# First projections of three batches moved from a phase ahead of the attention steps into them

**Trace summary.** The page is one execution under the profiler, slowest core; times in us unless marked ns, Lnnn a source line. Parts: engine busy times, 40 slices in busy tenths (PEclk is TensorE's granted clock), DMA queues, the critical chain, the costliest instruction groups (busy, mean ns, idle before and its releaser), DMA issues.

```text
span 1750.2 us, 31157 instructions
## 1 busy us (share of the span) xinstructions
PE 1570.1 (90%) x12796; PEld 783.0 (45%) x12796; DVE 1218.0 (70%) x2573; ACT 952.0 (54%) x1146; POOL 248.2 (14%) x282
## 2 busy tenths in 40 slices
PE   3504999999999999999999999999999999999996
PEld 1303444444444444544444444555455555555534
DVE  3301978887788877888877886677767756775731
ACT  1300066666566665566655667545655655555563
POOL 2300997500100001100010000110000000000001
PEclk8655599999999999999999999999999989999998
DMA  8612113100010000100001000011001000000000
GB/s 153 233 67 82 48 51 97 63 27 26 13 63 27 23 19 24 61 20 22 19 24 53 34 28 32 31 62 41 36 23 47 37 33 28 33 35 25 9 2 12
DMA packets 32286, 77.03 MB, mean 44 GB/s; under 512 B 4769, under 2 KB 16305, under 8 KB 27617
## 3 DMA queue, kind: packets, MB, share of 16 engines
q1 hardware_dynamic: 29360, 65.08, 11.0%
q0 software_dynamic: 2784, 9.96, 1.8%
HBM read 55.10 MB, written 20.01 MB: 43 GB/s over the span
## 4 chain that ended last, share of the span: by engine, by line
PE 70%; DVE 17%; SPq 6%; ACT 4%; issue 3%; DMA 1%; POOL 0%; POOLq 0%; DVEq 0%; ACTq 0%
PE PS L586 19%; PE PS L617 18%; PE PS L564 10%; DVE MX L793 9%; PE PS L547 8%; PE PS L659 4%; PE PS L600 3%; PE PS L665 3%; ACT WORK L700 3%; PE PS L670 2%; SPq L892 2%; DVE MXB L793 2%; DVE WORK L335 2%; SPq L1008 1%; DVE STATS L324 1%
## 5 line engine op out<-in xcount | busy, mean ns | idle before, releaser
L700 ACT ACTIVATE WORK<-PS 128x1024 f32<-128x1024 f32 (+3 forms) x896 | 787.1, 931 | 543.4 <-PE PS L547 360.1
L793 DVE TENSOR_REDUCE MX<-PS 128x1 f32<-128x512 f32 x1024 | 643.0, 683 | 195.6 <-PE PS L547 140.0
L617 PE MATMUL PS<-KA,QA 50*128 50x512 f32 (+3 forms) x1792 | 590.9, 469 | 25.0 <-DVE MX L793 11.4
L793 DVE TENSOR_REDUCE MXB<-PS 128x1 f32<-128x512 f32 (+3 forms) x768 | 387.5, 551 | 158.0 <-PE PS L547 100.4
L617 PEld LDWEIGHTS PS<-KA,QA 50*128 50x128 f32 x1792 | 263.1, 191 | 428.4 <-issue 199.2
L586 PE MATMUL PS<-WORK,V 128*9 128x512 f32 (+3 forms) x3584 | 433.9, 556 | 0.1
L564 PE MATMUL PS<-QA,KA 50*128 50x512 f32 (+3 forms) x1792 | 339.9, 421 | 17.7 <-ACT WORK L700 17.2
L564 PEld LDWEIGHTS PS<-QA,KA 50*128 50x128 f32 x1792 | 166.3, 188 | 94.9 <-ACT WORK L700 52.0
L864 POOL TENSOR_TENSOR RS<-VE,HALF 128x4 f32<-128x4 f32 x24 | 24.4, 1017 | 1100.5 <-DVE VE L331 1100.5
L547 PE MATMUL PS<-MASK,HALVES 64*128 64x128 bf16 x2048 | 178.2, 223 | 0.0
L547 PE MATMUL PS<-DIST,HALVES 64*128 64x128 bf16 x2048 | 170.4, 226 | 0.0
(11 more groups left out here) (81 smaller groups left out, 710.8 us busy)
## 6 DMA issues: line engine op xcount, KB each, us to landing
QA<-qs SPq DMA_DIRECT2D x128, 128.0 KB
KA<-ks SPq DMA_DIRECT2D x64, 256.0 KB
qs<-SPL SPq DMA_DIRECT2D x16, 512.0 KB, 2.7
ks<-SPL SPq DMA_DIRECT2D x16, 512.0 KB, 3.7
WORK<-in_up_w POOLq DMA_DIRECT2D x9, 512.0 KB, 4.0
WORK<-in_down_w POOLq DMA_DIRECT2D x9, 512.0 KB, 6.0
X<-in_x SPq DMA_DIRECT2D x4, 512.0 KB, 7.0
QA<-MT SPq DMA_DIRECT2D x128, 8.0 KB, 1.8
```

The lines of the kernel that those rows point to most:

```text
L617: mm = pe.matmul(bank_[:, 0:width], QA[rows, g, pair, qt * P:(qt + 1) * P], KA[rows, g, pair, half * CH:half * CH + width], start=True, st ...
L700: nc.scalar.activation(PR[:, t % 2, 2 * pair:2 * pair + 2, lo:CH], score_banks(n)[:, :, lo:CH], ACT.Exp).then_inc(A.exp_done, 1)
L793: nc.vector.tensor_reduce(to, bank_[:, 0:width], AX_X, ALU.max).then_inc(free, 1)
```

**Timings so far.**

| what | before |
|---|---|
| median of 3 runs | 1751.51 us (1747.87 to 1757.97) |
| profiled execution, its own time | 1752.07 us |
| its span | 1750.2 us |
| TensorE busy | 1570.1 us (90%) |
| VectorE busy | 1218.0 us (70%) |
| ScalarE busy | 952.0 us (54%) |
| GpSimd busy | 248.2 us (14%) |
| GpSimd, butterfly line L943 | 127.3 us, 158 instructions, 832 ns each |
| busy in 276 to 321 us (45 us) | TensorE 44.50, VectorE 39.12, ScalarE 30.15, GpSimd 35.01 |
| busy in 100 to 131 us (31 us) | none of the four; DMA share 0.13, 54 GB/s |
| granted clock, 131 to 175 / 175 to 230 / 230 to 270 us | 0.50 / 0.54 / 1.00 |

**Computes.**

```python
x = x + attn_a(layernorm(x))   # q, k, v by one weight; ALiBi bias; softmax over all keys
x = x + ffn(layernorm(x))      # W_exp, 9 butterfly stages, gelu, 9 butterfly stages, W_con
x = x + attn_b(layernorm(x))   # q, k, v by a latent of 64 and an up weight; rotation; causal
x = x + ffn(layernorm(x))
```

**Change tried.** The `begin_...` functions, their semaphores and the barrier go. The first projections become side items of a stage -1: `start` (statistics), `norm`, `normed`, `query` (0 and 1), `value`, `store`. Those of batch 0 stand ahead of the maxima of unit 0; the other six chunks follow at steps 1, 10, 19, 28, 37 and 46. On SyncE, unit 0 is loaded after the stores of batch 0, then the rows of batches 1 to 3 (`fetch 0`), units 1 to 3, and the weights of later stages (`fetch 1`). The fold becomes side items in unit 1. GpSimd runs four butterfly stages ahead and one after each `start` and `query` of the other chunks; before, it ran all 18 after the barrier in one row. COS and SIN hold buffers of these projections first and are loaded after them. In the last batch of the second layer the chunk items are placed closer together and earlier.

```diff
+            def begin(self):
+                c = [(-1, 0, j) for j in range(NC)]
+                ahead = [("start", x) for x in c] + [("norm", x, 0) for x in c] + [("normed", x, 0) for x in c]
+                for x in c:
+                    ahead += [("query", x, 0), ("query", x, 1), ("value", x)]
+                for x in c:
+                    ahead += [("store", x, 0), ("store", x, 1)]
+                ahead += [("load", 0), ("fetch", 0), ("load", 1), ("load", 2), ("load", 3), ("fetch", 1)]
+                self.early[-1] = ahead + self.early[-1]
+                self.batch_stored = {}
+                for n in range(NC, NC * B):
+                    c = (-1, *divmod(n, NC))
+                    t = 1 + 9 * (n - NC)
+                    self.late[t] += [("start", c)]
+                    self.late[t + 5] += [("norm", c, 0)]
+                    self.late[t + 6] += [("normed", c, 0)]
+                    self.late[t + 8] += [("query", c, 0)]
+                    self.late[t + 9] += [("query", c, 1)]
+                    self.late[t + 10] += [("value", c)]
+                    self.late[t + 12] += [("store", c, 0)]
+                    self.late[t + 13] += [("store", c, 1)]
...
-                self.late[self.first[3]] += [("widen", 0), ("widen", 1)]
+                self.late[self.first[4] - 4] += [("widen", 0), ("widen", 1)]
+                self.late[self.first[1]] += [("fold_in",)]
+                self.late[self.first[1] + 2] += [("fold", 0)]
+                self.late[self.first[1] + 3] += [("fold", 1)]
+                for u in range(G, len(self.units)):
+                    self.late[max(self.first[u - G + 1] - 1, self.batch_stored[1] + 2)] += [("load", u)]
...
+                if (stage, b) == (1, B - 1):
+                    t -= 2 * j
+                    for i, item in enumerate([("attended", c), ("project_out", c), ("norm", c, 0), ("normed", c, 0)]):
+                        self.late[t + i] += [item]
+                    self.late[t + 4] += [("expand", c, n) for n in range(HC)]
+                    self.late[t + 5] += [("contract", c)]
+                    self.late[t + 6] += [("output", c)]
+                    return
...
+                elif kind == "query":                        # ScalarE
+                    qk = item[2]
+                    if b:
+                        act.wait_ge(A.first_stored[b - 1], 64)
+                    if b > 1 or b and j:
+                        before = divmod(NC * b + j - 1, NC)
+                        act.wait_ge(A.low_done, A.low[(-1, *before), qk] + 1)
+                    for dst in (First.q32[First.of(b, j)][qk], SPL[:, j, qk, 0, :]):
+                        s = nc.scalar.activation(dst, bank_, ACT.Identity, bias=BQK[:, qk:qk + 1],
...
+                if kind == "fetch" and item[1] == 1:         # GpSimd
+                    widen(4)
+                if kind == "widen" and item[1] == 0:
+                    widen(2 * STAGES)
...
+                if stage < 0 and b and kind != "norm":
+                    widen(1)
...
-            begin_pe(pe)
-            begin(pe)
```

More of the change, by code:

```diff
@@ L1 @@
+import itertools
 from contextlib import ExitStack
@@ L145, in build, with of @@
         class First:
-            xn = [work(10 * j) for j in range(2)]
-            xt = [work(10 * j + 1) for j in range(2)]
-            q32 = [[work(10 * j + 2 + qk) for qk in range(2)] for j in range(2)]
+            xn = [work(0), work(4), COS[:, 0:CH]]
+            xt = [work(1), work(5), COS[:, CH:T]]
+            q32 = [[work(2), work(3)], [work(6), work(7)], [SIN[:, 0:CH], SIN[:, CH:T]]]
+            def of(b, j):
+                return 2 if b else j
         ROT = WDNT
-        DOWN = O[:, 0:3 * 8, :].rearrange("p (k j) c -> p k j c", k=3)
+        DOWN = O[:, KT:KT + 3 * 8, :].rearrange("p (k j) c -> p k j c", k=3)
         at = 8 * CH
@@ L244, in by_head @@
             return bank_.rearrange("p (t h d) -> p t h d", t=CT, h=H)
[L246 to L319, removed]
@@ L337, in normalize @@
             return s
[L339 to L361, removed]
         def store(sp, layer, b, j, qk, stored):
@@ L405, in build @@
             low_done = sem("low_done")
+            first_stored = sems("first_stored", B)
             stored = sems("stored", B)
-            BANKLESS = ("norm", "store", "output")
+            BANKLESS = ("start", "norm", "store", "output", "load", "fetch", "fold_in", "rotation")
             LOADS = 8
@@ L423, in __init__ @@
                 self.maxima()
-                for layer in range(2):
+                self.begin()
+                for stage in range(2):
                     for b in range(B):
                         for j in range(NC):
-                            self.chunk(layer, b, j)
-                self.late[self.first[3]] += [("widen", 0), ("widen", 1)]
+                            self.chunk(stage, b, j)
+                self.late[self.first[4] - 4] += [("widen", 0), ("widen", 1)]
[4 more added lines that the diff above has]
+                    self.late[max(self.first[u - G + 1] - 1, self.batch_stored[1] + 2)] += [("load", u)]
                 self.count()
@@ L491, in chunk @@
                 self.late[t + 7] += [("contract", c)]
-                if layer == 1:
+                if stage == 1:
                     self.late[t + 8] += [("output", c)]
@@ L521, in count @@
[L521 to L524, removed]
-                    if item[0] == "norm" and item[2] == 0:
-                        self.fed[item[1]] = len(self.fed)
-                    if item[0] == "norm":
-                        of = ("project_out", item[1]) if item[2] == 0 else ("contract", item[1])
-                        assert self.number[of] == n
+                            kind, c = item[0], item[-1] if len(item) == 2 else item[1] if len(item) > 2 else None
@@ new lines, in count @@
+                            if kind in ("start", "project_out") or kind == "contract" and c[0] == 0:
+                                self.number[item] = n
+                                n += 1
+                            elif kind == "norm":
+                                self.number[item] = len(norms)
+                                norms.append(item)
+                                if item[2] == 0 and c[0] >= 0:
+                                    self.fed[c] = len(self.fed)
+                            elif kind == "attended" and c[0] == 0:
+                                self.biased[c] = len(self.biased)
+                            elif kind == "turn" and item[3] == 1:
+                                self.number[item] = len(turns)
+                                turns.append(item)
@@ new lines, in count, with all_items @@
+                            if kind == "query" or kind == "turn" and item[3] == 1:
+                                self.low[c, item[2]] = len(self.low)
+                for item in norms:
+                    c = item[1]
+                    of = ("start", c) if c[0] < 0 else ("project_out", c) if item[2] == 0 else ("contract", c)
+                    assert self.number[of] == self.number[item]
+            def all_items(self):
+                return [x for t in range(-1, len(self.late) - 1) for x in self.items(t)]
@@ L632, in side @@
                     mm = turn(bank_, lambda t: OT[:, i, t * P:(t + 1) * P])
+                elif kind == "fold":
+                    pe.wait_ge(fold, 4)
+                    for k_ in (range(2), range(2, 3))[item[1]]:
+                        for j in range(D // (2 * DH)):
+                            if k_ < 2:
+                                kinds = slice(2 * k_, 2 * k_ + 2)
+                                to = bank_[:, 2 * k_ * P:2 * (k_ + 1) * P].rearrange("p (k d h) -> p k h d", k=2, h=H)
+                            else:
+                                kinds = slice(4, 5)
+                                to = bank_[:, 0:P].rearrange("p (k h d) -> p k h d", k=1, h=H)
+                            mm = pe.matmul(to[:, :, 2 * j:2 * j + 2, :], DOWN[:, k_, j, :], BD[:, kinds, :, :],
+                                           start=True, stop=True)
                 elif kind == "widen":
@@ L642, in side @@
                     c = item[1]
-                    layer, b, j = c
+                    stage, b, j = c
+                    xn = First.xn[First.of(b, j)] if stage < 0 else Buffers.xn[j]
+                    xt = First.xt[First.of(b, j)] if stage < 0 else Buffers.xt[j]
                     if kind == "attended":
                         for g in range(G):
-                            A.wait_used(pe, "out", G * (B * layer + b) + g, j)
+                            A.wait_used(pe, "out", G * (B * stage + b) + g, j)
                         mm = turn(bank_, lambda t: O[:, b * KT + j * CT + t, :])
@@ L667, in side @@
                                                WDN[:, n, :], start=(n == 0), stop=(n == HC - 1))
+                    elif kind == "query":
+                        A.wait_used(pe, "normed", c, 0)
```

(168 more changed lines are left out.)

126 lines of the change are left out of this document (40 added, 86 removed).

**Predicted.** The prediction took TensorE as the limit in the steps and SyncE's queue, fold and unit 0's maxima as the chain before them. Sum: 1751.5 - 91 + 30 + 12 - 8 = about 1694 us, range 1668 to 1724.

**After the run.** Faster: a run takes 1.1% less time than it did.

| what | before | after |
|---|---|---|
| median | 1750.16 us (4 runs) | 1732.21 us (4 runs, 1730.38 to 1736.84) |
| ratio, 95% interval | | 0.9894 [0.9856, 0.9931] |
| profiled execution, its own time | 1752.07 us | 1736.84 us |
| its span | 1750.2 us | 1735.0 us |
| first scores (step 0) | 217.3 us | 154.6 us |

The change makes the kernel 1.1% faster. The end of a unit is read from the start of its second copy of the attention output (ScalarE, OT<-PS, L739 before and L704 after). Step 0 comes 62.7 us earlier, and 13.3 us of that are left at the end of unit 3. From there to the end the two traces take 1333.0 and 1331.1 us. Units 20, 24 and 28 take from 52 to 57 us from trace to trace: in those of 57 the granted clock fell to 0.5 for some 13.7 us at their start, in those of 52 it did not. So whole times scatter, and the experiments are read at step 0 and at the end of unit 3 too.

What follows compares the result with a forecast made beforehand.

Steps and rivals of the forecast that it cites:

- Step 0: Start of the first scores, behind SyncE's in-order queue: expected near 126 us, 91 us earlier than before.
- The steps: Main part after the first scores, TensorE having no room: 30 us for moved work plus 12 us for waits given back.
- Six chunks: Later projections moved among the attention steps: 25 us of TensorE time by their two largest rows.
- The fold: Work moved into unit 1: about 5 us at full clock, since 10.4 was taken at the low one.
- The wait behind GpSimd: VectorE waiting on GpSimd's power behind a butterfly stage: 12 us together with ScalarE's query evictions delaying exponentials.
- The tail: End of the kernel: last batch's first chunk no longer stands in front of the second, 8 us gained.

**Why the forecast had the direction and not the size.**

The kernel became faster, by 18 us instead of the 57 forecast. The main cause of the measured outcome: step 0 starts 62.7 us earlier, because the first phase projects one batch instead of four, and 49.4 us of that are paid back in the first four units (199.9 us before, 249.3 after), into which the rest of the projections and the fold went. That leaves 13.3 us; the further 4.6 us of the medians were not traced. Of the 43.7 us between the forecast 57 and these 13.3, 28.3 belong to step 0, 7.4 to the steps and 8 to the tail.

**Step 0 (forecast 126 us, measured 154.6).** This is the step that failed most. The mechanism was named rightly: the maxima of unit 0 go through the same queue as the loads ahead of them. The sizes failed. The stores landed at 47.8 us, not 38; why was not tested. From there to the issue of the maxima the queue took 100.9 us, not 81 (61 for the loads of four units and 20 for the two fetches, a figure given without a row). The fetches, of the rows and of the later weights, held it for 23.6 and 26.5 us, 50 in place of 20; the issues of unit 0's loads held it for 5 in place of 16, and units 1 to 3 for the 45 forecast. And the queue was taken for a matter of issuing alone. With only the later weights moved behind the maxima, the maxima were issued at 122.5 us and landed up to 20.3 us later, the last 8 of their 64 packets behind 106 packets of unit loads, and step 0 came at 146.6 us. With nine butterfly stages ahead instead of four as well, step 0 came at 154.9 us; with units 2 and 3 loaded behind the maxima too, these landed in 1.8 us and step 0 came at 127.4 us: 27.5 us earlier than with those loads in front, 24.9 us of it still there at the end of the fourth unit, and 1710.2 us instead of 1733.5 in all. So the cause of the largest error is shown: bulk loads that nobody needs yet, in front of four transfers of 8 KB that everybody waits for. That 127.4 is close to the forecast 126 is chance: the maxima were ready at 120.8 us there and at 121.2 in the changed kernel, not near 100, as unit 0 had landed at some 76 us and not at 54.

A unit's loads are slow by themselves: from 100 to 131 us of the kernel before nothing else moved, and they had a DMA share of 0.13 at 54 GB/s, as much as two of sixteen engines. The Trainium skill, page "DMA: Bandwidth & Descriptors", section "Why a DMA increments its semaphore by 16 and not by 1", says that the number of engines a transfer is spread over must divide its access patterns' outermost size; here that is a broadcast of 2, and the share of 0.13 agrees. No run spread them otherwise.

**The steps (forecast 42 us lost, measured 49.4).** The sum was nearly right, the reason given for its largest term was not. Six chunks were put at 25 us of TensorE work. Two undisturbed chunks (steps 35 to 41 and 53 to 58) cost 4.3 and 3.3 us against the same steps before, so six cost about 23 by an estimate from these two. But with three quarters of their matmul columns left out they still cost 3.7 and 3.0 us, and the third unit, at full clock, took 53.7 us against 55.4 with all columns and 47.7 before the change. So most of what is paid is the passage of a chunk through the engines in their order. By the rows of one step that is above all ScalarE's two evictions per query (1.4 us) in front of the exponentials; no run left them out. A busy share of 99% on TensorE did not say that only its own work counts; ScalarE, with 30 of 45 us, has about 0.9 us to spare in a step of 2.8.

The fold cost 5.9 us, near the 5 forecast (with nine butterfly stages ahead, two steps took 14.9 us with it, and 9.0 us with it elsewhere). The wait behind GpSimd, put at 12 us with ScalarE's evictions, cost 13.4 us by itself: with nine butterfly stages ahead instead of four, the second unit took 62.8 us instead of 76.2. TensorE waited 8.85 us for a normalization whose power stood behind a stage on GpSimd, and the granted clock was at its lower level (1.2 GHz) for 13.7 us from 217.3 us on. With the stage behind the second query alone moved, 7 of these us came back, as the normalization met another stage. Nine stages ahead gave nothing in all, since step 0 came 7.7 us later and a cast in the first unit met a stage.

One small term was missed: the result of the butterflies, finished on GpSimd at 344.4 us, is handed over only behind a power in GpSimd's order. TensorE waited 2.6 us for it at 391 us, and then had the lower clock for 6.8 us. Step 61 took 10.4 us against 4.5 before; some 2 of these 6 us had stood in step 49 before, so the net is about 4. With these terms some 46 of the 49.4 us are told.

**The tail (forecast 8 us gained, measured none).** The first output projection of the last batch keeps its step in the change, and only what follows it is placed earlier. The output projections of the two chunks start 18.44 us apart before and after. From the end of the last unit but one to the end of the kernel both take 60.0 us: the last unit became 2.5 us longer (24.5 before, 26.9 after), and what follows it 2.4 us shorter. So the items changed their place without a gain.

**What to carry to other kernels.**

Moving a first phase into the steps pays by what still stands in front of step 0, so put only what step 0 needs ahead of it in its DMA queue, by landing and not by issue; moving two unit loads and the rows of later batches back in the queue was worth 23 us here, more than the 18 of the whole change. Price a moved item by the step that it lengthens, on every in-order engine that handles it, not by the busy time of the fullest engine alone. Where a helper engine gets bulk work between small results that others wait for, look at how long one portion of the bulk is.

**What the hardware showed that had not been expected.**

VectorE was held up by GpSimd. A normalization of four operations took 1.11 us with GpSimd idle, 3.20 us beside a butterfly stage's operations on one partition and 5.68 us beside those on 128 partitions. A cast of 32 elements took 0.17 us with GpSimd idle, 0.26 to 0.69 us beside operations on one partition, and 4.88 us beside a run of operations on 128 partitions (with nine stages ahead). Reductions from PSUM took 0.68 us either way. GpSimd itself lost nothing: the stage beside the normalization of 5.68 us took 9.56 us, others 9.6 to 9.7. The Trainium skill, page "SBUF — State Buffer", section "Who interferes with whom", says that copies, casts and `tensor_scalar` can take a port pair shared with GpSimd and that `tensor_reduce` never contends; these rows agree, and the cast waited over several GpSimd operations, not one.

The last of four transfers of 8 KB, issued at 126.2 us on a queue that issued nothing more, landed 20.3 us later behind unit loads, though the DMA engines were busy by about an eighth in that time; without those loads such a transfer landed in 1.8 us.
